# Moving 384 of 1616 indirect scatters from the count-building stage into the Chebyshev stage

## The edit

The build stage no longer packs or scatters any record of the third layer: the calls on ScalarE and GpSimd, and the buffers, are gone. The loop in the Chebyshev stage begins at tile 0 instead of 384 and runs over all 1616 tiles, in groups of 4 as before.

```diff
-IN_BUILD, AT_BUILD = 8 * (NB - 1), 4
-IN_CHEB, AT_CHEB = T - IN_BUILD, 4
-assert IN_BUILD % (2 * AT_BUILD) == 0 and IN_CHEB % (2 * AT_CHEB) == 0
+IN_CHEB, AT_CHEB = T, 4
+assert IN_CHEB % (2 * AT_CHEB) == 0
...
-        pack2 = RecordsOfLayer2(nc, sb, c2, "a", sem, edges2, AT_BUILD, 0, IN_BUILD)
...
-                        if b in (4, 9) and sends:
-                            t = 1 if b == 9 else 0
-                            pack2.pack(act, s, s * 2 + t, t, isinstance(s, int) and s == 0)
...
-                        if b in (4, 9) and sends:
-                            t = 1 if b == 9 else 0
-                            pack2.put(pool, s * 2 + t, t, passed_pool)
                 rows_of(pool, body)
-                pack2.finish(pool)
...
-        pack2 = RecordsOfLayer2(nc, sb, c4, "c", sem, edges2, AT_CHEB, IN_BUILD, IN_CHEB)
+        pack2 = RecordsOfLayer2(nc, sb, c4, "c", sem, edges2, AT_CHEB, 0, IN_CHEB)
```

## The computation

```python
def reference(x, src, dst, edge_attr_40, edge_type_8, edge_weight, edge_weight1, ...):
    # L0: lhat(v) = segment_sum(w[:, None] * v[src], dst), with w = -dis[src] * dis[dst]
    tx = lhat(node_emb)
    for k in range(2, K):                       # K = 16
        tx_new = 2.0 * lhat(tx) - tx_prev
        out = out + tx_new @ weights[k]
        tx_prev, tx = (tx, tx_new)
    ...
    # L2: the third layer, over the same edges
    h1 = relu(einsum('ni,rij->nrj', inputs, weight1) + bias1)
    h2 = einsum('nrj,rjo->nro', h1, weight2)
    msg = h2[src, rel_type] * norm              # rel_type = edge_type_8, norm = edge_weight1
    agg = segment_sum(msg, dst, num_segments=6250)
    return relu(agg + bias2)
    ...
```

## Baseline

| what | before |
|---|---|
| median of 3 runs | 12047.03 us |
| profiled execution | 12045.87 us, span 12042.8 us |
| PE busy | 8717.8 us (72%) |
| POOL (GpSimd) busy | 7071.8 us (59%) |
| DVE (VectorE) busy | 6077.5 us (50%) |
| ACT (ScalarE) busy | 2474.5 us (21%) |
| build stage, last of its GpSimd scatters | starts 2432.1 to 4000.6 us |
| cheb stage, its GpSimd scatters | starts 4071.2 to 5758.8 us |

### Its profile

The page is one execution under the profiler, slowest core; times in us unless marked ns, Lnnn a source line. Parts: engine busy times, 40 slices in busy tenths (PEclk is TensorE's granted clock), DMA queues, the critical chain, the costliest instruction groups (busy, mean ns, idle before and its releaser), DMA issues. The chain is left out here.

```text
span 12042.8 us, 250915 instructions
## 1 busy us (share of the span) xinstructions
PE 8717.8 (72%) x68869; PEld 7294.0 (61%) x68870; DVE 6077.5 (50%) x22963; ACT 2474.5 (21%) x7481; POOL 7071.8 (59%) x7563
## 2 busy tenths in 40 slices
PE   5888888655555499999998799999997433333336
PEld 4666666411111299999998688888884333333326
DVE  7444444388888755555553356666663222222232
ACT  1333333244444200000000122222221000000000
POOL 2777777544445567666001277777771577777750
PEclk9999999966666699999997555555555555555557
DMA  4111111144443398989885222222223111111133
GB/s 171 33 33 32 33 33 32 44 145 149 151 143 133 121 268 263 265 265 265 265 259 157 53 51 51 51 50 51 51 51 32 29 21 21 21 21 21 21 35 116
DMA packets 939602, 1205.82 MB, mean 100 GB/s; under 512 B 557709, under 2 KB 752702, under 8 KB 932558
## 3 DMA queue, kind: packets, MB, share of 16 engines
q1 hardware_dynamic: 395362, 815.18, 22.6%
q0 software_dynamic: 220704, 159.52, 9.1%
q10 hardware_dynamic: 323406, 229.86, 6.4%
HBM read 894.03 MB, written 309.92 MB: 100 GB/s over the span
## 5 line engine op out<-in xcount | busy, mean ns | idle before, releaser
L1100 PE MATMUL acc<-parts,cbuf 128*128 128x144 bf16 x36015 | 2264.5, 227 | 140.3 <-DVE parts L1178 140.2
L1100 PEld LDWEIGHTS acc<-parts,cbuf 128*128 128x128 fp8e4 x36015 | 2262.0, 98 | 142.8 <-issue 142.8
L1359 POOL DMA_INDIRECT got<-u_table,ring x1808 | 1718.4, 950 | 569.6 <-issue 436.9
L1359 POOL DMA_INDIRECT got<-r_table,ring x1808 | 1714.1, 948 | 561.1 <-issue 518.4
L299 POOL DMA_INDIRECT sorted<-record_s,row_s x1616 | 1609.4, 996 | 704.6 <-issue 699.8
L1718 PE MATMUL sum<-got,onehot 128*128 128x48 f32 x3616 | 868.1, 415 | 1430.2 <-issue 1005.3
L1718 PEld LDWEIGHTS sum<-got,onehot 128*128 128x128 f32 x3616 | 805.3, 328 | 1493.1 <-issue 1046.1
L2179 POOL DMA_INDIRECT sorted<-record2c,row2c x1232 | 1180.8, 958 | 519.0 <-issue 387.0
L834 PE MATMUL acc_b<-at_dst,at_src 128*128 128x512 bf16 x2272 | 897.7, 557 | 771.1 <-DVE at_dst L945 293.1
L834 PEld LDWEIGHTS acc_b<-at_dst,at_src 128*128 128x128 bf16 x2272 | 281.5, 124 | 1387.8 <-issue 1357.0
L945 DVE TENSOR_SCALAR at_dst<-lanes_b,doff,ends_b 128x512 bf16<-128x512 f16 x2272 | 1012.8, 446 | 0.0
(11 more groups left out here) (315 smaller groups left out, 13992.3 us busy)
## 6 DMA issues: line engine op xcount, KB each, us to landing
cbuf<-strips SPq DMA_DIRECT2D x784, 784.0 KB
counts<-wide_b ACTq DMA_DIRECT2D x98, 768.0 KB
counts<-wide_b ACTq DMA_DIRECT2D x49, 1024.0 KB
sorted<-fill_s SPq DMA_DIRECT2D x76, 516.0 KB
rec_b<-sorted SPq DMA_DIRECT2D x114, 344.0 KB
rec<-sorted SPq DMA_DIRECT2D x456, 86.0 KB
strips<-narrow_b ACTq DMA_DIRECT2D x12, 3136.0 KB, 13.4
record_s<-in_attr ACTq DMA_DIRECT2D x404, 80.0 KB, 2.5
```

The source lines that it names most:

```text
L1100: mm = nc.tensor.matmul(acc[u][:, 0:W3], cbuf[:, u, s * P:(s + 1) * P], parts[:, slot, s, :], start=(s == 0), stop=(s == NB - 1))
L1359: pool.indirect_dma_start(out=got[:, slot, j, :], out_offset=None, in_=table, in_offset=bass.IndirectOffsetOnAxis(ap=ring[:, ring_slot, j: ...
```

## A guess before measuring

VectorE was taken to bound the build stage and TensorE the Chebyshev stage. Lateness and stretching together were to save about 40 us in the build stage, the Chebyshev stage nothing: 12047 - 40 = 12007 us, range 11955 to 12045 us.

## Measured

New time over old: 0.9985, so close to no change.

The kernel after takes 12024.19 us, the median of 17 runs (12011.80 to 12041.58); the kernel before, run on the same chips, takes 12044.22 us (12029.14 to 12052.48). The ratio is 0.9985 with a 95% interval of 0.9978 to 0.9992: about 18 us saved (0.15%), within 10 to 26 us. The direction is the forecast one and the size is half of it: 12007 us had been forecast.

A forecast was written before the change was run, and what follows sets the result against it.

The forecast's parts named there:

- the moved scatters are free in the Chebyshev stage: Chebyshev stage: TensorE sets the pace, busy 390.02 us of 400 with scatters, 390.16 without, so scatters cost its end nothing.
- the room that was forecast: Chebyshev stage: the last scatter starts at about 6285 us, passes end near 6475 us, leaving some 190 us.
- The strongest way to the other side: Chebyshev stage: with DMA contention 1616 scatters need 2456 us against about 2400; without build gain, about 12100 us total.
- VectorE sets the pace of the build stage: Build stage: VectorE's two one-hot operations leave only 185.0 us idle in 1200 us, 44.0 us of it ending with TensorE.
- The term for lateness: Build stage: scatters and packing delay evacuation and casts, reaching VectorE through TensorE; a third to half of at most 60 us.
- The term for stretching: Build stage: each scatter lengthens VectorE's small one-hots by some 0.03 to 0.07 us, 10 to 25 us for 384.

## Looking back

### Why the prediction was right in direction and twice too large

**The cause of the gain.** 384 indirect scatters left GpSimd's queue in the build stage, and this was enough to make it 19 us shorter: with the scatters left out and ScalarE's packing kept, the stage's matmuls spanned 1623.6 us, as after the change (1623.5), against 1642.5 and 1647.7 us in two traces of the kernel before. The total was 0.9983 of before, the change's own 0.9985. Without scatters ScalarE's packing costs nothing that shows.

**That the moved scatters are free in the Chebyshev stage held.** The forecast was that 384 more scatters in a stage that TensorE fills cost its end nothing. The 1616 scatters started from 4051.6 to 6251.6 us, 1.36 us each, and the passes' last matmul started at 6441.6 us, which leaves 190 us, the room that was forecast. With only 1232 scatters there the passes spanned 2304.4 us, with all 1616 they spanned 2305.5 us; traces of kernels with equal numbers of scatters there differ by up to 7 us, so a cost of a few us would not show. The strongest way to the other side, a loop that outlasts the passes, did not come near.

**That VectorE sets the pace of the build stage was wrong.** The forecast let every us saved on VectorE shorten the stage by a us. The change made its one-hot operations 89.3 us cheaper in sum and its busy time 70.7 us shorter, and the stage paid out 19.0 us; VectorE's idle time grew by 49.9 us. With GpSimd's casts cut to 4 elements as well, another 166.1 us went from these operations and the stage grew no shorter (1632.4 us). With 77.6 us of extra work put on VectorE the stage grew by 10.7 us. TensorE doesn't set the pace alone either: 132 to 186 us more of register loads in its queue cost 28.3 us. The runs show no engine whose time passes through in full. In the trace of the kernel before VectorE waits 55.3 us for chunks that TensorE has used, TensorE 293.1 us for one-hots and 267.0 us for banks that ScalarE has cleared, ScalarE 668.3 us for banks that TensorE has filled. Time taken from one came back as waiting for another.

**The term for lateness, a third to a half of 60 us, stood on a wait that did not shrink.** The step was that scatters and packing make the casts late, and that this reaches VectorE as waiting for TensorE, of which 20 to 30 us would go. These waits rose instead, from 55.3 to 83.9 us. Of the 40 us that were forecast, this is the half that was not there. The casts were late, but what their lateness did is seen elsewhere: they then ran back to back, and a one-hot operation beside them took up to 2.47 us where 0.25 to 0.40 is usual, with 47 of them over 1 us before and none after.

**The term for stretching, 0.03 to 0.07 us a scatter, was mis-sized in two places that nearly cancelled.** The operations were stretched by 89.3 us for 384 scatters, 0.23 us each, three to eight times the forecast. But only a part of it reached the end: the whole gain of the stage is 19.0 us for 384, 0.05 us each. That this lies within the 10 to 25 us set down for the term is luck, one size too small against one share too large. The Trainium skill, "SBUF — State Buffer", section "Who interferes with whom", says that GpSimd and a VectorE operation in a 2-port mode take a shared port pair as a lock. The traces agree for the casts: a 128x128 one-hot takes 0.24 us alone, and its mean fell from 301 to 250 ns when the casts were made tiny. The scatters add to it, 324 against 301 ns. Sorted by what overlapped them in the trace of the kernel before, such one-hots take 295 ns beside scatters only, 493 beside casts only and 771 where both met; after the change, with casts only, 453.

**What stays open** is by which path the scatters cost 19 us. The long one-hots behind held-up casts are the likeliest, as TensorE is seen to wait for one (3.02 us), but no run took them away alone. Extra one-hots on VectorE, spread evenly, cost 10.7 us for 54.2 us of its busy time; at that rate the 70.7 us that the scatters took would make about 14 of the 19 us, an estimate. ScalarE's wait for the last casts before it sends the fp8 strips fell from 26.3 to 10.4 us over 13 sends, but moving all scatters ahead of these casts took the wait away and the kernel still took 1.0005 of before (0.9995 to 1.0014). With the packing done an eighth as often the scatters cost 8 us in place of 19 in one trace, and the total was 0.999 of before (0.998 to 1.0). There 22 one-hots took over 1 us instead of 47, and GpSimd waited 2.5 us for the packing instead of 82.7; which of the two matters was not tested.

The forecast of 12007 us was therefore 17 us too low; the range of 11955 to 12045 held 12024.19 us. The range held because it reached down to almost no gain, not because the mechanism given for the build stage was right. The chances leaned to a gain over 0.2% (0.66); 0.15% was measured.

### What to carry to other kernels

In a loop where three engines hand small buffers round, the busiest engine isn't thereby the pace: before pricing a gain on it, ask whether its freed time would be seen by the next engine, and take a small fraction (here nothing to about a quarter of VectorE's busy time) unless a run shows more. Look at the longest operation and not only at the mean and the median: here the scatters' mark was a few operations of 1 to 2.5 us. Side work belongs in a stage that one engine fills alone and long enough: the Chebyshev stage took 384 more scatters at no cost that shows, while 384 cost the build stage 19 us and the next 384, in bursts twice as long, cost 83 us. Read the sequencer's own lines as well; of the 222.8 us that VectorE idled as issue after the change, 165.8 us lay within register loads of 1.8 us and more on its queue, which the groups of busy instructions don't show.

### What the hardware showed that was not expected

- A register load from SBUF on TensorE's queue takes at least 2.38 us for 10 registers and 2.85 us for 12, 0.23 us a register; on VectorE's queue 8 registers take at least 1.82 us. In the build stage each of the two queues makes 284 of them. The Trainium skill, "Runtime: NRT & Kernel Launch", section "Instruction fetch mechanics", states about 200 ns a register for TENSOR_LOAD. The loads here read a table in SBUF, and the slope measured is near that figure.
- The cost of scatters on GpSimd is far from linear: 19 us for 384 in the build stage in bursts of four, 82.6 us more for 768 in bursts of eight, at which point GpSimd is busy 1158.14 of 1726 us.
- Scatters hurt VectorE less by running beside it (295 against about 245 ns for a 128x128 one-hot) than by holding casts up: behind a scatter casts run back to back, and one-hots beside them took up to 2.47 us, with 768 scatters up to 3.83 us.
- The same work can be free or not, by what waits for it: without scatters ScalarE's packing made no difference to the build span (1623.6 and 1623.5 us), and with them, making it rare took 10.7 us off in one trace. GpSimd then no longer stood waiting for it (2.5 against 82.7 us).
